# A fused decoder layer: the context softmax in two stages with a running maximum instead of one

**Trace summary.** One profiled execution on the slowest core, in us unless ns is written; L12 is line 12 of the kernel. 1 busy time (PEld: TensorE's weight loads), 2 busy tenths in 40 slices (PEclk: granted clock), 3 DMA queues, 4 the chain that ended last, 5 costly groups with the idle time before them and its releaser, 6 DMA issues.

```text
span 181.2 us, 2558 instructions
## 1 busy us (share of the span) xinstructions
PE 156.5 (86%) x858; PEld 122.5 (68%) x858; DVE 125.9 (69%) x223; ACT 106.1 (59%) x236; POOL 60.6 (33%) x59
## 2 busy tenths in 40 slices
PE   0969995999589969399999999999799985799992
PEld 0848873888367758278888786878598865344781
DVE  2647759996789998556888889798397995313331
ACT  2544537652178687557868787786758650796320
POOL 4100000798146575072391927548020200000000
PEclk9999999999999999969999999999999999699999
DMA  5999999999999999999999999649900000000001
GB/s 170 312 394 259 227 226 193 192 218 225 225 226 222 154 188 237 290 218 287 172 276 225 257 191 371 258 109 213 288 34 0 5 0 0 0 0 0 4 0 58
DMA packets 50142, 31.37 MB, mean 173 GB/s; under 512 B 15568, under 2 KB 44240, under 8 KB 50128
## 3 DMA queue, kind: packets, MB, share of 16 engines
q1 hardware_dynamic: 50128, 31.20, 77.8%
HBM read 30.93 MB, written 0.26 MB: 172 GB/s over the span
## 4 chain that ended last, share of the span: by engine, by line
PE 58%; DMA 13%; DVE 10%; issue 9%; ACT 4%; SPq 3%; POOL 1%; POOLq 0%; ACTq 0%
PE bank L438 8%; PE bank L624 8%; PE bank L538 8%; PE bank L514 6%; PE bank L515 6%; PE bank L516 6%; DMA raw<-in_L_ffn_W_down 5%; PE bank L445 4%; DMA raw<-in_ctx 4%; DMA raw<-in_L_attn_w_qkv 4%; DVE turned L801 3%; PE bank L569 2%; DVE ffn_wt L873 2%; DVE wt_lo L807 2%; PE bank L641 2%
## 5 line engine op out<-in xcount | busy, mean ns | idle before, releaser
L401 POOL TENSOR_TENSOR wt_lo<-turned,wt_hi 128x512 fp32r<-128x512 f32 x37 | 48.5, 1331 | 45.7 <-ACT wt_hi L663 45.6
L663 ACT ACTIVATE wt_hi<-bank 128x512 fp32r<-128x512 f32 x48 | 29.0, 608 | 24.0 <-PE bank L438 24.0
L807 DVE TENSOR_TENSOR wt_lo<-bank,wt_hi 128x512 fp32r<-128x512 f32 x48 | 32.5, 680 | 12.6 <-ACT wt_hi L663 12.4
L663 ACT ACTIVATE wt_hi<-turned 128x512 fp32r<-128x512 f32 x48 | 29.5, 631 | 16.5 <-DVE turned L801 13.6
L438 PE MATMUL bank<-ident,raw 128*128 128x128 f32 x192 | 29.9, 283 | 7.9 <-DMA raw<-in_ctx 6.6
L438 PEld LDWEIGHTS bank<-ident,raw 128*128 128x128 f32 x192 | 24.9, 147 | 14.2 <-issue 6.6
L801 DVE STREAM_TRANSPOSE turned<-raw 128x512 f32<-128x512 f32 x44 | 28.9, 680 | 1.2 <-DMA raw<-in_L_attn_w_qkv 1.0
L514 PE MATMUL bank<-wt_hi,xT_hi 128*128 128x512 f32 x56 | 25.3, 452 | 0.0
L515 PE MATMUL bank<-wt_lo,xT_hi 128*128 128x512 f32 x56 | 22.3, 398 | 0.0
L516 PE MATMUL bank<-wt_hi,xT_lo 128*128 128x512 f32 x56 | 22.3, 398 | 0.0
L415 POOL TENSOR_TENSOR p_sb<-p_sb,s_inv 128x512 f32<-128x512 f32 x8 | 8.3, 1043 | 32.0 <-DVE s_inv L943 32.0
(11 more groups left out here) (111 smaller groups left out, 257.6 us busy)
## 6 DMA issues: line engine op xcount, KB each, us to landing
raw<-in_L_attn_w_qkv SPq DMA_DIRECT2D x44, 256.0 KB, 7.3
raw<-in_L_attn_w_dense SPq DMA_DIRECT2D x8, 1024.0 KB, 10.2
raw<-in_ctx SPq DMA_DIRECT2D x3, 1024.0 KB, 10.0
ffn_wt<-in_L_ffn_W_gate SPq DMA_DIRECT2D x4, 448.0 KB, 8.1
ffn_wt<-in_L_ffn_W_up SPq DMA_DIRECT2D x4, 448.0 KB, 9.1
raw<-in_L_ffn_W_down SPq DMA_DIRECT2D x4, 448.0 KB, 7.1
raw<-in_ctx SPq DMA_DIRECT2D x4, 256.0 KB, 4.2
ffn_wt<-in_L_attn_w_qkv SPq DMA_DIRECT2D x4, 256.0 KB, 5.9
```

What stands on the lines that cost most here:

```text
L401: nc.gpsimd.tensor_tensor(wt_lo[:, u % WT_SLOTS, :], turned[:, nth[u] % TURN_SLOTS, :], wt_hi[:, u % WT_SLOTS, :].bitcast(F32), ALU.subtra ...
L663: nc.scalar.activation(wt_hi[:, u % WT_SLOTS, :], src, ACT.Copy).then_inc(signal, 1)
L807: nc.vector.tensor_tensor(wt_lo[:, u % WT_SLOTS, :], src, wt_hi[:, u % WT_SLOTS, :].bitcast(F32), ALU.subtract).then_inc(shared_lo_ready i ...
```

**Timings so far.**

| | us |
|---|---|
| median of 3 runs | 183.64 |
| lowest, highest | 181.81, 184.82 |
| profiled execution, its span | 181.2 |
| TensorE busy | 156.5 (86%) |
| VectorE busy | 125.9 (69%) |
| ScalarE busy | 106.1 (59%) |
| GpSimd busy | 60.6 (33%) |
| chain that ended last, by engine | PE 58%, DMA 13%, DVE 10%, issue 9%, ACT 4% |

**Reference program.**

```python
# x: (1, 128, 512), ctx_4096: (1, 2048, 512), all float32; attention weights float32, FFN weights float16
def _L0_xattn_ref(query, key):
    a = jnp.einsum('bqd,bkd->bqk', query, key)
    e = jax.nn.softmax(a, axis=-1)
    c = jnp.einsum('bqk,bkd->bqd', e, key)
    return c
x = x + _L0_xattn_ref(_layernorm(x, axis=-1), ctx_4096)
x = x + _L0_attn_ref(_layernorm(x, axis=-1), L0_attn_w_qkv, L0_attn_w_dense)     # causal, 32 heads, 8 KV heads
x = x + _L0_ffn_ref(_layernorm(x, axis=-1), L0_ffn_W_gate, L0_ffn_W_up, L0_ffn_W_down)
```

**Change tried.** Blocks 0 to 2 get a running maximum of their own; their exponentials are taken with it, and their transposes are put among the last score products. The product of these three blocks with the context goes over the full 512 columns into bank 7. Block 3 gets the maximum of all four; its transposes come between the products of blocks 1 and 2, and its product goes in two halves of 256 columns to banks 3 and 4. The copies of the transposed probabilities of blocks 0 to 2 move from VectorE to ScalarE; that of block 3 stays on VectorE and waits for the fourth group of transposes. A shrink factor, exp(old maximum - new maximum), joins the two parts: VectorE adds the early part scaled by shrink/total, then the late part scaled by 1/total. The number of multiply-adds on TensorE stays as it was.

```diff
@@ -122,9 +122,12 @@
         var_eps = sb("var_eps", [P, 3])
         minus_half = sb("minus_half", [P, 1])
         x_max = sb("x_max", [P, NCTX])
+        x_runmax = sb("x_runmax", [P, 2])
         x_negmax = sb("x_negmax", [P, 2])
+        x_shrink = sb("x_shrink", [P, 1])
         x_sum = sb("x_sum", [P, NCTX])
         x_tot = sb("x_tot", [P, 2])
+        x_scale = sb("x_scale", [P, 2])
         s_max = sb("s_max", [P, NQ, G])
         s_negmax = sb("s_negmax", [P, NQ, G])
         s_sum = sb("s_sum", [P, NQ, G])
@@ -173,7 +176,7 @@
 
         norm_bank = [[bank[7], bank[6]], [bank[5], bank[6]], [bank[5], bank[6]]]
 
-        x_half = [bank[7][:, 0:D // 2], bank[3][:, 0:D // 2]]
+        x_early, x_late = bank[7], bank[3:5]
         scores, xpose, att_out, dense = bank[4:8]
 
         dense_last = bank[3]
...
@@ -521,25 +526,36 @@
             transpose_norm(0)
 
 
+            def transpose_x_probs(b):
+                pe.wait_ge(x_exp_ready, b + 1)
+                transpose4(x_scores[b], lambda t: xp_sb[:, b, t * P:(t + 1) * P], x_pT_ready)
+
+            def early_values(b):
+                pe.wait_ge(x_pT_copied, b + 1)
+                for t in range(TB):
+                    mm = nc.tensor.matmul(x_early[:], xpT_sb[:, b, t * P:(t + 1) * P], raw[:, b, t, :],
+                                          start=(b == 0 and t == 0), stop=(b == NCTX - 2 and t == TB - 1))
+                mm.then_inc(x_pv_done, 1)
+
+            def late_values(b):
+                pe.wait_ge(x_last_copied, 1)
+                for n in range(2):
+                    s = slice(n * D // 2, (n + 1) * D // 2)
+                    for t in range(TB):
+                        mm = nc.tensor.matmul(x_late[n][:, s], xpT_sb[:, b, t * P:(t + 1) * P], raw[:, b, t, s],
+                                              start=(t == 0), stop=(t == TB - 1))
+                    mm.then_inc(x_pv_done, 1)
+
             for u in range(NCTX * TB):
                 transposes_to(u + LEAD + 1)
                 product(u)
-
-
-            for b in range(NCTX):
-                pe.wait_ge(x_exp_ready, b + 1)
-                transpose4(x_scores[b], lambda t: xp_sb[:, b, t * P:(t + 1) * P], x_pT_ready)
-            for b in range(NCTX):
-                pe.wait_ge(x_pT_copied, b + 1)
-
-                last = b == NCTX - 1
-                for n, t in ([(n, t) for n in range(2) for t in range(TB)] if last else
-                             [(n, t) for t in range(TB) for n in range(2)]):
-                    mm = nc.tensor.matmul(x_half[n], xpT_sb[:, b, t * P:(t + 1) * P],
-                                          raw[:, b, t, n * D // 2:(n + 1) * D // 2],
-                                          start=(b == 0 and t == 0), stop=(last and t == TB - 1))
-                    if t == TB - 1 and (last or n == 1):
-                        mm.then_inc(x_pv_done, 1)
+                if u >= NCTX * TB - (NCTX - 1):
+                    transpose_x_probs(u - (NCTX * TB - (NCTX - 1)))
+            for b in range(NCTX - 2):
+                early_values(b)
+            transpose_x_probs(NCTX - 1)
+            early_values(NCTX - 2)
+            late_values(NCTX - 1)
             transpose_norm(1)
 
             transposed = {"qk": 0, "probs": 0}
@@ -688,10 +704,20 @@
             norm_high(0, xT_hi)
             for u in range(NCTX * TB):
                 highs_to(u + LEAD + 1)
+            def x_exp(b, m):
+                nc.scalar.activation(xp_sb[:, b, :], x_scores[b][:], ACT.Exp, bias=x_negmax[:, m:m + 1],
+                                     accum_out=x_sum[:, b:b + 1]).then_inc(x_exp_ready, 1)
+
             act.wait_ge(x_negmax_ready, 1)
-            for b in range(NCTX):
-                nc.scalar.activation(xp_sb[:, b, :], x_scores[b][:], ACT.Exp, bias=x_negmax[:, 0:1],
-                                     accum_out=x_sum[:, b:b + 1]).then_inc(x_exp_ready, 1)
+            for b in range(NCTX - 1):
+                x_exp(b, 0)
+            for b in range(NCTX - 1):
+                act.wait_ge(x_pT_ready, b + 1)
+                nc.scalar.activation(xpT_sb[:, b, :], x_scores[b][:], ACT.Copy).then_inc(x_pT_copied, 1)
+            act.wait_ge(x_negmax_ready, 2)
+            x_exp(NCTX - 1, 1)
+            nc.scalar.activation(x_shrink[:], x_runmax[:, 0:1], ACT.Exp,
+                                 bias=x_negmax[:, 1:2]).then_inc(x_shrink_ready, 1)
             turned_highs_to(PV_AHEAD)
             norm_high(1, xT_hi)
 
@@ -885,25 +911,39 @@
                     dve.wait_ge(unit_used, u + 1)
                     nc.vector.tensor_reduce(x_max[:, b:b + 1], x_scores[b][:], AX_X, ALU.max).then_inc(dve_done, 1)
                     chain[0] += 1
-            dve.wait_ge(dve_done, chain[0])
-            link(nc.vector.tensor_reduce(x_negmax[:, 1:2], x_max[:], AX_X, ALU.max))
-            nc.vector.tensor_scalar(x_negmax[:, 0:1], x_negmax[:, 1:2], -1.0, None, ALU.mult).then_inc(x_negmax_ready, 1)
+                    if b < NCTX - 2:
+                        continue
+
+                    m = b - (NCTX - 2)
+                    dve.wait_ge(dve_done, chain[0])
+                    if m == 0:
+                        link(nc.vector.tensor_reduce(x_runmax[:, 0:1], x_max[:, 0:NCTX - 1], AX_X, ALU.max))
+                    else:
+                        link(nc.vector.tensor_tensor(x_runmax[:, 1:2], x_runmax[:, 0:1], x_max[:, b:b + 1], ALU.max))
+                    nc.vector.tensor_scalar(x_negmax[:, m:m + 1], x_runmax[:, m:m + 1], -1.0, None,
+                                            ALU.mult).then_inc(x_negmax_ready, 1)
             turns_to(X_AHEAD)
-            for b in range(NCTX):
-                dve.wait_ge(x_pT_ready, b + 1)
-                nc.vector.tensor_copy(xpT_sb[:, b, :], x_scores[b][:]).then_inc(x_pT_copied, 1)
-            link(nc.vector.tensor_reduce(x_tot[:, 0:1], x_sum[:], AX_X, ALU.add))
-            link(nc.vector.reciprocal(x_tot[:, 1:2], x_tot[:, 0:1]))
+            dve.wait_ge(x_pT_ready, NCTX)
+            nc.vector.tensor_copy(xpT_sb[:, NCTX - 1, :], x_scores[NCTX - 1][:]).then_inc(x_last_copied, 1)
+            link(nc.vector.tensor_reduce(x_tot[:, 0:1], x_sum[:, 0:NCTX - 1], AX_X, ALU.add))
+            dve.wait_ge(x_shrink_ready, 1)
+            link(nc.vector.scalar_tensor_tensor(out=x_tot[:, 1:2], in0=x_tot[:, 0:1], scalar=x_shrink[:],
+                                                in1=x_sum[:, NCTX - 1:NCTX], op0=ALU.mult, op1=ALU.add))
+            link(nc.vector.reciprocal(x_scale[:, 1:2], x_tot[:, 1:2]))
+            link(nc.vector.tensor_tensor(x_scale[:, 0:1], x_scale[:, 1:2], x_shrink[:], ALU.mult))
             for u in range(X_AHEAD, PV_AHEAD):
                 shared_lows_to(u - TURN_SLOTS + 1)
                 turns_to(u + 1)
             shared_lows_to(PV_AHEAD)
 
+            dve.wait_ge(x_pv_done, NCTX - 1)
+            link(nc.vector.scalar_tensor_tensor(out=x1_sb[:], in0=x_early[:], scalar=x_scale[:, 0:1],
+                                                in1=x_sb[:], op0=ALU.mult, op1=ALU.add))
             for n in range(2):
                 s = slice(n * D // 2, (n + 1) * D // 2)
                 dve.wait_ge(x_pv_done, NCTX + n)
-                link(nc.vector.scalar_tensor_tensor(out=x1_sb[:, s], in0=x_half[n], scalar=x_tot[:, 1:2],
-                                                    in1=x_sb[:, s], op0=ALU.mult, op1=ALU.add))
+                link(nc.vector.scalar_tensor_tensor(out=x1_sb[:, s], in0=x_late[n][:, s], scalar=x_scale[:, 1:2],
+                                                    in1=x1_sb[:, s], op0=ALU.mult, op1=ALU.add))
                 half_stats(1, n, x1_sb)
 
             dve.wait_ge(dve_done, chain[0])
```

More of the change, by code:

```diff
@@ L211, in perceiver_layer_kernel @@
         x_pT_copied = sem("x_pT_copied")
+        x_last_copied = sem("x_last_copied")
+        x_shrink_ready = sem("x_shrink_ready")
         x_pv_done = sem("x_pv_done")
```

**Outcome.** New time over old: 1.0219, so slower.

The changed kernel took 186.76 us (median of 4 runs, 186.08 to 187.34) against 182.8 us; the ratio is 1.0219 with a 95% interval of 1.017 to 1.0267. The same kernel, run once more beside the experiments, gave 1.0123 (1.0065 to 1.0182), so the change makes the kernel slower by 1.2 to 2.2%; the two intervals together run from 0.65 to 2.67%. The profiled execution has a span of 184.2 us against 181.2. The ratios compare undisturbed executions only, which is why they can differ from those of the medians of all runs.

The account below looks back on a forecast made before the run. TensorE looked like the limit around the change, but VectorE was expected to lose more: 3.0 us late plus 1.5 for slow clock, 4.5, less 1.0 and 1.6, about 2 staying; forecast 185.6 us, range 182.6 to 188.2.

Parts of the forecast that it names:

- TensorE finishes the context product earlier, near 43.5: Product with the context: early exponentials remove idle time ahead of it, so TensorE ends near 43.5 instead of 45.8, gaining about 2.3 us.
- VectorE takes up its turned units near 38.2, and x1 is 3.0 late: VectorE after block 3's transposes: turned units from 38.2 instead of 33.47; last late half with statistics ends near 49.8, not 46.75.
- the strongest way to the other side: VectorE's backlog: drains faster without low parts colliding with GpSimd; remaining lateness ends in the weight wait, for 182.3 us; no separate chance.
- TensorE is idle for some 6 us, and its clock after that adds 1.5: TensorE after the context product: idle some 6 us waiting for x1, then slow, adding 1.5 us.
- 1.0 vanishes in VectorE's wait for the weights: VectorE's weight wait at 75.25: absorbs 1.0 of 4.5 us; a full DMA queue paces the weights, so earlier slots don't help.
- 1.6 comes back as the slow clock at 77 us is spared: TensorE after the gap at the weight wait: the slow clock there, 1.6 us, may go too.
- About 2 stays: End of the kernel: about 2 us of loss remains, since TensorE is nearly always busy from 78.4 on.

**Why the prediction was right, and where its sizes were off.**

**The main cause.** The change puts the transposes of block 3's probabilities behind two products with the context on TensorE, and VectorE waits for them before it goes on to the turned weight units, which stand ahead of the additions to x in its program (their result is called x1 below). VectorE waited 4.27 us there and took up those units at 38.30 instead of 33.47. With the transposes moved ahead of the second product, and all else of the change left in, the kernel took 183.43 us and was level with the kernel before (ratio 1.0027, 0.9971 to 1.0082). With VectorE held up in the same place in the kernel before, and nothing of the change in it, the kernel took 187.26 us beside 186.91 for the changed one; there it was held longer than in the changed kernel (6.80 us), so the size is near but not the same case. So the late VectorE is both needed for the loss and enough for one of this size; the second maximum, the shrink factor and the added pass over x cost at most a small part (x1 was 0.32 later with the transposes moved, and the interval ends at 0.8%).

**TensorE finishes the context product earlier, near 43.5.** Right: 43.71 against 45.75. It gains nothing, since the consumer comes at 47.51. Even with VectorE's wait cut to 0.83 us, TensorE was idle for 4.01 us before the norm.

**VectorE takes up its turned units near 38.2, and x1 is 3.0 late.** The chain was right, the sum a little short: the units are taken up at 38.30, and the last statistics end at 50.09 instead of 46.74, 3.35 late. Of the 0.35 more, 0.3 is that the turned units ended at 47.59 and not near 47.3. Most of that is my addition: 38.2 and 9.3 make 47.5.

**The backlog does not drain faster.** That was the strongest way to the other side. From the first low part (the rest left when a weight unit is split) to the end of the last one took 9.29 us against 9.30. The collisions came back in their new place: a low part that VectorE makes while GpSimd makes another took 1.46 us (at 40.91), one without a neighbour 0.69 (at 38.30). The Trainium skill, SBUF — State Buffer, section "Who interferes with whom", has this as a rule: a VectorE instruction with two SBUF inputs contends with a GpSimd instruction that reads SBUF. The 1.46 and the 0.69 us agree with it. The one that fell away had cost VectorE nothing: in the kernel before its first low part took 0.70 beside GpSimd, and GpSimd's two took 2.96 instead of 2.49.

**TensorE is idle for some 6 us, and its clock after that adds 1.5.** The right mechanism, too small. My own times give 7 us of idle time, from 43.5 to the norm behind 49.8, and it measured 7.06. After it the granted clock was 0.65 between 50 and 58 us, and lateness grew from 3.35 to 5.24, by 1.9. With the idle time filled by seven matmuls without use, the clock stayed at full rate there, the stage was 1.9 us shorter at the same readiness of x1, and the median fell from 186.91 to 184.93, with intervals that overlap. The Trainium skill, TensorE: Matmul & The Clock Gate, section "What's actually happening", describes a gate that throttles the engine by default and is released by activity. The trace agrees in direction: slow after 7.06 us without work, at full rate with that time filled.

**1.0 vanishes in VectorE's wait for the weights.** Right: lateness is 5.22 before that point and 4.10 after it, 1.1 less, and VectorE no longer waits there. Nor were the loads of the weights issued sooner for raw slots that were free about 2.5 us earlier: 64.27 against 64.20.

**1.6 comes back as the slow clock at 77 us is spared.** Right in kind: the idle time there is 2.06 instead of 3.21, the granted clock behind it 1.00 (80 to 86 us) instead of 0.61 (76 to 80), and lateness falls from 4.10 to 2.69, by 1.4.

**About 2 stays.** This is where the sum was short. It has 3.0 + 1.5 - 1.0 - 1.6 = 1.9, and the profiled execution is 3.0 longer. Up to 86 us the terms measured 3.35 + 1.9 - 1.1 - 1.4, which leaves 2.7: 0.35 more from VectorE, 0.4 from the first clock term, 0.2 from the second, less 0.1 at the wait for the weights. From there to the end it grows to 3.0: at about 130 us VectorE waits 3.54 instead of 3.11 us for the weights of the last FFN matrix. I had taken all that follows 78 us as fixed, and why these weights come later stays open. The first comparison puts the loss at 4.0 us (186.76 against 182.8). The later one puts it at 3.2 us by the medians (186.91 against 183.71) and at 2.3 by the ratio (1.0123, 1.0065 to 1.0182), which takes in the forecast 2. That 185.6 us lies only 1.2 under the measured 186.76 is in part luck: the forecast was a loss of 2.0 on 183.64, and the kernel before, run beside the change, came out 0.8 lower, at 182.8. Whether the loss is under or over 2% stays open (1.0219, 1.017 to 1.0267).

**What to carry to other kernels.**

Giving an engine earlier work is worth something only if the consumer of the result is free by then. Here TensorE gained 2.0 us, while a wait that moved to a later place in VectorE's program held up 9.3 us of other work that stood ahead of the real consumer. When a change interleaves two streams on one engine, look at each wait of the other engines for the new position of its signal, add all that stands behind the wait in program order, and compare the end of that with the start of the consumer. Idle time that this opens on TensorE can cost a second time, as a low clock after it (1.9 us here), and a later wait for data can give some of the lateness back (1.1 us here).

**What the runs showed of the hardware that I had not expected.**

My sum has a low clock behind idle times of 3.21 us and more, and none behind those near 2 us. The traces show that 2 us can go either way. After 2.06 us the changed kernel kept a granted clock of 1.00 (80 to 86 us), in its second trace after 2.09 us too. After 2.08 us the changed kernel with its long idle time filled fell to 0.50 within a microsecond of work at full rate, and with the fourth group of transposes moved ahead it had 0.84 between 80 and 86 us, also after 2.08. After 1.97 us the kernel before with the added wait on VectorE fell to 0.50 (31 to 33 us), where the kernel before as it is, with 1.98 us in the same place, did not. Runs of one kernel spread over several microseconds (181.23 to 188.64 for the kernel before), and the mean granted clock was 0.981 in the fastest and 0.952 in the slowest of them, though not in step in between (182.21 us at 0.969, 183.52 at 0.981). What decides it in a given execution stays open.
